# Two-layer graph transformer on one core: order of routing, unit loads and late slots in the expert stages

### Which function is being tuned?

```python
xn = _layernorm(x)
x = x + L0_gnn(xn, edges) + L0_mix(xn)
x = x + L0_ffn(_layernorm(x))          # 8 experts, top 2, 768 -> 192 -> 384 -> 768
xn = _layernorm(x)
x = x + L1_gnn(xn, edges) + L1_mix(xn) # mixer: h = layernorm(xn); qkv = h @ w_qkv; ...
x = x + L1_ffn(_layernorm(x))          # 8 experts, top 2, 768 -> 1152 -> 768
# both expert networks, in words of the code:
for e in range(NE):
    h = gelu(x @ W1[e] + b1[e])        # L0 has a second hidden layer
    y = h @ W2[e] + b2[e]
    out = out + gate[..., e:e + 1] * y # gate is 0 for experts that were not chosen
```

### Which lines change?

In both expert networks VectorE writes the slots' node numbers before it forms the late slots' gates, and copies the transposed gates after slot 0's split rather than before the first weight splits; TensorE waits for them one turn later. The late slots' one-hot matrices and the split of the output bias move from behind the last turn into the last turns. TensorE does the six first bias products in one group, then the six products of the first late slot, and the other bias products in two pairs. For the first network, the mixer's unit U_MIX1 is loaded once the last expert unit of its place is done with, and split on ScalarE and VectorE around the last late slot; the ScalarE half of unit U_MIX1 + 1 moves behind the meeting of the engines, into the mixer's first tile. ScalarE's store of a slot's rows and the loads of the output bias are issued after the first part of a turn's first layer instead of after its last.

```diff
@@ -575,6 +575,7 @@
         UNIT_AT = [unit_places(n) for n in range(2)]
 
 
+        LAST_IN_FIRST = max(u for u, at_u in enumerate(UNIT_AT[0]) if at_u[0] == 0)
         FIRST = [3, RING]
 
 
@@ -897,9 +898,12 @@
 
             expert_loads(0, [by_unit(a["L0_ffn_W1"], 0, 0), by_unit(a["L0_ffn_W2"], 0, 1), by_unit(a["L0_ffn_W3"], 0, 2)])
 
+            sp.wait_ge(e_lo[0], RAWS + LAST_IN_FIRST + 1)
+            load(Unit(U_MIX1), chunks(a["L1_mix_w_qkv"])[:, :, wcols(0)])
             sp.wait_ge(e_lo[0], RAWS + SPLITS[0])
-
-            with sp.Fori(0, 3) as i:
+            load(Unit(U_MIX1 + 1), chunks(a["L1_mix_w_qkv"])[:, :, wcols(1)])
+
+            with sp.Fori(1, 3) as i:
                 for c in range(2):
                     load(Unit(U_MIX1 + c, i, 2), chunks(a["L1_mix_w_qkv"])[:, :, ds((2 * i + c) * WCOL, WCOL)])
             for c in range(2):
@@ -1287,20 +1291,19 @@
                             if l == 0 and j == NEXT_AFTER[n] and v + 1 < XSLOTS:
                                 transposed_hi(0, v + 1)
                             high()
-                        if i == 0 and 0 < turn <= STORED:
-                            rows_out(turn - 1)
-                        if i == 0 and turn == STORED:
-                            act.wait_ge(cleared, 16 + n + 1)
-                            for row in (0, EXPERTS, LOW_ROW):
-                                act.dma_start(out_b_f[row:row + EXPERTS, :], out_bias).then_inc(gate_in, 16)
+                            if i == 0 and j == 0 and 0 < turn <= STORED:
+                                rows_out(turn - 1)
+                            if i == 0 and j == 0 and turn == STORED:
+                                act.wait_ge(cleared, 16 + n + 1)
+                                for row in (0, EXPERTS, LOW_ROW):
+                                    act.dma_start(out_b_f[row:row + EXPERTS, :], out_bias).then_inc(gate_in, 16)
                     if turn == -1:
                         for _ in range(RING - FIRST[n]):
                             high()
+                if n == 0:
+                    act.wait_ge(e_used[0], LAST_IN_FIRST + 1)
+                    unit_hi(U_MIX1)
                 late_out(XSLOTS - 1)
-                if n == 0:
-                    act.wait_ge(e_used[0], SPLITS[0])
-                    for c in range(2):
-                        unit_hi(U_MIX1 + c)
 
             experts(0, a["L0_ffn_Wg"], a["L0_ffn_bg"], a["L0_ffn_b3"], [a["L0_ffn_b1"], a["L0_ffn_b2"]])
             end_phase(act, "act", 3)
@@ -1315,6 +1318,8 @@
                 act.activation(std[:, t:t + 1], mv[:, t, 1:2], ACT.Sqrt, bias=eps_col[:, :])
                 act.activation(std2[:, t:t + 1], mv[:, t, 1:2], ACT.Sqrt, bias=eps2_col[:, :], scale=1.0 + EPS).then_inc(ln_std, 1)
                 tile_hi(TR_MIX_IN, t)
+                if t == 0:
+                    unit_hi(U_MIX1 + 1)
             for n, (rows, start) in enumerate(((Q, PR_Q), (K, PR_K))):
                 unit_hi(U_MIX1 + 2 + 2 * n)
                 for t in range(TILES):
@@ -1974,8 +1979,14 @@
                 order.wait()
                 vec.tensor_tensor(comb_s[:, :, EXPERTS:2 * EXPERTS], comb[:, :, :], f32(comb_s[:, :, 0:EXPERTS]), ALU.subtract).then_inc(comb_ready, 1)
                 flat_gate = gate[:, :, :].rearrange("p t k -> p (t k)")
+                order.step(vec.tensor_scalar(stored_f, slot_f, float(STORED), None, ALU.is_lt))
+                order.wait()
+                order.step(vec.tensor_tensor(place[:, :], place_f[:, :], stored_f, ALU.mult))
+                order.wait()
+                vec.wait_ge(routes_full, 2 * n + 1)
+                vec.tensor_copy(slot_node, ps[:, INVERSE_BANK, 0:XSLOTS]).then_inc(placed, 1)
+                order.step(vec.tensor_copy(late_node, ps[:, INVERSE_BANK, STORED:XSLOTS]))
                 order.step(vec.tensor_reduce(flat_gate, gate_of[:, :, :, :].rearrange("p t k e -> p (t k) e"), AX.X, ALU.add))
-                order.step(vec.tensor_scalar(stored_f, slot_f, float(STORED), None, ALU.is_lt))
                 order.wait()
                 for i in range(LATE):
                     ins = vec.scalar_tensor_tensor(late_gate[:, :, i], slot_f, float(STORED + i), flat_gate, ALU.is_equal, ALU.mult)
@@ -1983,22 +1994,12 @@
                         order.step(ins)
                     else:
                         ins.then_inc(comb_ready, 1)
-                order.step(vec.tensor_tensor(place[:, :], place_f[:, :], stored_f, ALU.mult))
-                order.wait()
                 vec.wait_ge(comb_ready, 2 * (n + 1))
                 order.step(vec.tensor_tensor(flat_gate, flat_gate, stored_f, ALU.mult))
                 order.wait()
-                vec.wait_ge(routes_full, 2 * n + 1)
-                order.step(vec.tensor_copy(late_node, ps[:, INVERSE_BANK, STORED:XSLOTS]))
-                order.wait()
-                vec.tensor_copy(slot_node, ps[:, INVERSE_BANK, 0:XSLOTS]).then_inc(placed, 1)
                 hots = [P, XSLOTS, P]
                 vec.tensor_tensor(slot_hot[:, :, :], slot_expert_f[:, :].unsqueeze(2).broadcast_to(hots),
                                   iota_p[:, :].unsqueeze(2).broadcast_to(hots), ALU.is_equal).then_inc(in_b_ready, 1)
-                vec.wait_ge(routes_full, 2 * (n + 1))
-                vec.tensor_copy(combT[:, 0:FULL * P], ps[0:STACK, COMB_BANKS[n][0], 0:FULL * P]).then_inc(combT_ready, 1)
-                vec.tensor_copy(combT[:, FULL * P:COLS], ps[0:STACK, COMB_BANKS[n][1], 0:P]).then_inc(combT_ready, 1)
-                vec.tensor_copy(gate_row, ps[:, COMB_BANKS[n][1], P:P + LATE]).then_inc(combT_ready, 1)
                 last = len(LAYERS[n]) - 1
                 lows = groups = 0
                 turn = turns(n)[0]
@@ -2034,6 +2035,21 @@
                         hi, lo = late_rows[i]
                         vec.scalar_tensor_tensor(lo[:, cols], ps[:, bank, 0:width], gate_row[:, i:i + 1], f32(hi[:, cols]), ALU.mult, ALU.subtract).then_inc(y_used[n], 1)
 
+                def late_matrices():
+
+                    for i in range(LATE):
+                        v = STORED + i
+                        vec.wait_ge(masks, 2 + 9 * n + 7 + i + 1)
+                        vec.tensor_tensor(late_row[v % 2], slot_in[v % 2][:, 0:COLS], late_node[:, i:i + 1].broadcast_to([P, COLS]), ALU.is_equal).then_inc(in_b_ready, 1)
+
+                def late_biases():
+
+                    vec.wait_ge(gate_in, 16 * 5 * (n + 1))
+                    order.step(vec.tensor_copy(out_b, out_b_f))
+                    order.wait()
+                    low_rows = slice(LOW_ROW, STACK)
+                    vec.tensor_tensor(out_b[low_rows, :], out_b_f[low_rows, :], f32(out_b[low_rows, :]), ALU.subtract).then_inc(in_b_ready, 1)
+
                 def output(v):
 
                     if v >= 2:
@@ -2045,14 +2061,23 @@
                 for _ in range(FIRST_LO[n]):
                     low()
                 transposed_lo(0, 0)
+                vec.wait_ge(routes_full, 2 * (n + 1))
+                vec.tensor_copy(combT[:, 0:FULL * P], ps[0:STACK, COMB_BANKS[n][0], 0:FULL * P]).then_inc(combT_ready, 1)
+                vec.tensor_copy(combT[:, FULL * P:COLS], ps[0:STACK, COMB_BANKS[n][1], 0:P]).then_inc(combT_ready, 1)
+                vec.tensor_copy(gate_row, ps[:, COMB_BANKS[n][1], P:P + LATE]).then_inc(combT_ready, 1)
                 for turn in turns(n):
+                    if n == 1 and turn > STORED:
+                        late_matrices()
                     for l, v in visits(n, turn):
                         if l > 0:
                             transposed_lo(l, v)
                     if 0 < turn <= STORED:
                         output(turn - 1)
+                        if n == 0 and turn == STORED:
+                            late_matrices()
                     elif turn > STORED:
                         late_out(turn - 1)
+                        late_biases()
                     if turn > turns(n)[0]:
                         low()
                     lows_left = sum(parts(n, l) for l, _ in visits(n, turn)) - 1
@@ -2066,20 +2091,12 @@
                     if turn == -1:
                         for _ in range(RING - FIRST_LO[n]):
                             low()
-                for i in range(LATE):
-                    v = STORED + i
-                    vec.wait_ge(masks, 2 + 9 * n + 7 + i + 1)
-                    vec.tensor_tensor(late_row[v % 2], slot_in[v % 2][:, 0:COLS], late_node[:, i:i + 1].broadcast_to([P, COLS]), ALU.is_equal).then_inc(in_b_ready, 1)
-                vec.wait_ge(gate_in, 16 * 5 * (n + 1))
-                order.step(vec.tensor_copy(out_b, out_b_f))
-                order.wait()
-                low_rows = slice(LOW_ROW, STACK)
-                vec.tensor_tensor(out_b[low_rows, :], out_b_f[low_rows, :], f32(out_b[low_rows, :]), ALU.subtract).then_inc(in_b_ready, 1)
                 if n == 1:
                     for t in range(FULL - 1):
                         expert_sums(1, t)
```

(12 more changed lines are left out.)

### What does the profiler show before the change?

One profiled execution on the slowest core, in us unless ns is written; L12 is line 12 of the kernel. 1 busy time (PEld: TensorE's weight loads), 2 busy tenths in 40 slices (PEclk: granted clock), 3 DMA queues, 4 the chain that ended last, 5 costly groups with the idle time before them and its releaser, 6 DMA issues. The chain is left out here.

```text
span 2289.1 us, 32546 instructions
## 1 busy us (share of the span) xinstructions
PE 2105.3 (92%) x12886; PEld 2033.5 (89%) x12886; DVE 1433.6 (63%) x2327; ACT 926.2 (40%) x1228; POOL 441.1 (19%) x244
## 2 busy tenths in 40 slices
PE   6998999999999999999969969878899868999998
PEld 6898999998999999999959959777888868999998
DVE  7655555555763233333369975266995687888888
ACT  2342255555341111111137822214622334777773
POOL 1674200000301433434012122200000001110102
PEclk9999999999999999999979989998999987999999
DMA  3222233333330211110059951201112036999997
GB/s 108 43 50 64 90 115 120 132 120 122 125 130 33 83 42 42 42 63 21 15 181 340 337 189 62 69 14 47 65 57 96 15 119 255 359 361 379 369 369 259
DMA packets 116755, 314.82 MB, mean 138 GB/s; under 512 B 14170, under 2 KB 82810, under 8 KB 101373
## 3 DMA queue, kind: packets, MB, share of 16 engines
q1 hardware_dynamic: 98346, 269.60, 32.9%
q0 software_dynamic: 6880, 21.37, 3.1%
q10 hardware_dynamic: 11378, 21.78, 2.8%
HBM read 278.32 MB, written 34.30 MB: 137 GB/s over the span
## 5 line engine op out<-in xcount | busy, mean ns | idle before, releaser
L717 PE MATMUL banks<-weight_hi,xt_hi 128*128 128x384 f32 (+2 forms) x2208 | 739.0, 335 | 43.9 <-DVE xt_lo L1518 22.4
L720 PE MATMUL banks<-weight_lo,xt_hi 128*128 128x384 f32 (+2 forms) x2208 | 723.0, 327 | 0.0
L721 PE MATMUL banks<-weight_hi,xt_lo 128*128 128x384 f32 (+2 forms) x2208 | 722.3, 327 | 0.0
L717 PEld LDWEIGHTS banks<-weight_hi,xt_hi 128*128 128x128 f32 x2208 | 423.3, 192 | 55.7 <-issue 23.9
L720 PEld LDWEIGHTS banks<-weight_lo,xt_hi 128*128 128x128 f32 x2208 | 423.1, 192 | 0.4 <-issue 0.2
L721 PEld LDWEIGHTS banks<-weight_hi,xt_lo 128*128 128x128 f32 x2208 | 422.3, 191 | 0.0
L2015 DVE TENSOR_TENSOR weight_lo<-weight_raw,weight_hi 128x2304 fp32r<-128x2304 f32 (+2 forms) x153 | 339.5, 2239 | 47.5 <-ACT weight_hi L1243 47.1
L1243 ACT ACTIVATE weight_hi<-weight_raw 128x2304 fp32r<-128x2304 f32 (+2 forms) x153 | 286.8, 1883 | 89.5 <-DMA weight_raw<-L_ffn_w_in 57.5
L924 POOL TENSOR_TENSOR weight_hi<-weight_raw,columns 128x2304 fp32r<-128x2304 f32 x20 | 80.6, 4028 | 690.1 <-DMA weight_raw<-L_gnn_root_in 322.8
L1746 DVE TENSOR_TENSOR held_lo<-banks,held_hi 128x384 fp32r<-128x384 f32 x80 | 44.6, 557 | 213.0 <-ACT held_hi L1170 213.0
L2676 PE MATMUL banks<-held_hi,a_rel 128*128 128x384 f32 (+1 forms) x550 | 171.5, 340 | 2.8 <-ACT a_rel L1185 2.8
(11 more groups left out here) (447 smaller groups left out, 3634.0 us busy)
## 6 DMA issues: line engine op xcount, KB each, us to landing
weight_raw<-L_ffn_w_in SPq DMA_DIRECT2D x102, 1152.0 KB, 7.3
weight_raw<-L_gnn_W_in SPq DMA_DIRECT2D x32, 1152.0 KB
weight_raw<-L_ffn_W_in SPq DMA_DIRECT2D x17, 1152.0 KB, 10.6
products<-bias_rows SPq DMA_DIRECT2D x80, 192.0 KB, 1.9
slot_out<-bias_rows ACTq DMA_DIRECT2D x30, 384.0 KB, 8.3
weight_raw<-L_ffn_W_in SPq DMA_DIRECT2D x17, 576.0 KB
product_back<-products SPq DMA_DIRECT2D x10, 960.0 KB, 4.6
weight_raw<-L_mix_w_qkv_in SPq DMA_DIRECT2D x6, 1152.0 KB
```

The lines of the kernel that those rows point to most:

```text
L717: ins = pe.matmul(dst, s[0], m[0], start=start, stop=False)
L720: pe.matmul(dst, s[0], m[1], start=False, stop=False)
L721: return pe.matmul(dst, s[1], m[0], start=False, stop=stop)
```

### How fast was the old version?

| | |
|---|---|
| time, median of 3 runs | 2298.26 us (2295.58 to 2299.2) |
| the profiled execution: its own time, its span | 2290.91 us, 2289.1 us |
| TensorE busy | 2105.3 us, 92% of the span |
| VectorE (DVE) busy | 1433.6 us, 63% |
| ScalarE (ACT) busy | 926.2 us, 40% |
| GpSimd (POOL) busy | 441.1 us, 19% |
| mean granted TensorE clock | 0.969 |
| DMA | 314.82 MB, mean 138 GB/s |
| expert network of the first block, from first gather to mixer | about 1179 to 1348 us |
| expert network of the second block, from first gather | about 1894 us to the end |

### What did the forecast say?

TensorE, busy 92% of the span, was taken as the bound, so only its waits could pay. Gains of 0.7 + 7.6 + 2.1 + 2.8 = 13.2 us turn 2298.26 into 2285.0 us, range 2279.5 to 2291.0.

### What happened to the run time?

Run time stayed within half a per cent, down by 0.38%.

The changed kernel took 2288.68 us (median of 6 runs, 2286.41 to 2289.82), the kernel before 2298.07 us in the same comparison. The ratio is 0.9962, 95% interval 0.9949 to 0.9975: 5.7 to 11.7 us less. Timed again in the experiments it took 2290.68 against 2297.53 us, ratio 0.9969 (0.9959 to 0.9979).

What follows compares the result with a forecast made beforehand.

Steps and rivals of the forecast that it cites:

- idle time: VectorE's tail at the end: matrices (1.55 us) and bias split (about 1.5 us) go into gaps, so the tail shrinks.
- First routes: Routes of the first expert layer: VectorE is free in time, only the earlier node numbers count; 0.7 us gained.
- Second routes: Routes of the second expert layer: slot 0's split goes ahead of two weight splits, first product starts sooner; 2.1 us.
- Behind the first network: First layer to mixer: without ScalarE's late split the phase ends with the late products near 1343, not 1348.1; 5.1 us.
- The mixer's first tiles: Mixer's start: VectorE's half of the first unit (2.56 us) leaves the chain that paces these tiles; 2.5 us.
- The end: Last late matmuls: grouping bias products leaves three groups instead of ten, and VectorE's tail shrinks too; 2.8 us.
- The rival named in the prediction: Early load and gathers share nearly full DMA, moved VectorE work delays splits: 3 us stay, 2295 us; same 0.05.

### Why was the prediction right in its range and wrong in its parts?

The prediction was 2285.0 us, range 2279.5 to 2291.0, faster with 0.93; measured were 2288.68 us, 9.4 us less than before (interval 5.7 to 11.7). The sign and the range held. Of the 13.2 us forecast, two traces of the changed kernel show 3.8 and 4.7 in the stretches that were changed, and the second comparison, at 2290.68 us, lies just inside the range. That the range held is in part luck: the stretches delivered about a third of the sum, and nothing in the forecast accounts for what the medians gained beyond them.

The main cause of the gain is that two things left the path behind the first network together: ScalarE's split of a mixer unit whose load came late, and TensorE's changes of shape in the late products. This stretch and the mixer's first tiles hold 3.7 and 3.3 us of the 3.8 and 4.7 found. With the mixer's part alone (one unit of its weights loaded early and split around the last late slot) the kernel took 2291.17 us against 2296.61 (ratio 0.9983), and in its trace the meeting of the engines came 4.4 us sooner; with the grouping of the bias products alone it took 2296.04 (ratio 0.9995), nothing measurable; with the grouping taken out of the changed kernel it took 2296.26, 5.6 us more than with it. Of these 5.6 the late products account for 1.9 and 2.7 us, by their length in the traces. Each part uncovers the other: as long as the late load ends the phase, faster products only wait for it.

The largest part of the shortfall comes from the one-hot matrices, which the forecast had put into "idle time". That is the step that failed: it was read from gaps, without asking when a gap begins, what ends it and what comes right behind it. VectorE works in order, so what stands in its queue ahead of the split of slot 16's hidden rows delays that split.

- In the first network the gap was real (2.50 us in the kernel before, ended by ScalarE's half of a weight unit), and with the matrices and the bias split moved alone the matrices fitted in: TensorE's wait stayed at 2.80 us. They need GpSimd's row of indices, though, which waits for the store of slot 13, and beside the mixer's early load that store took 7.3 us instead of 5.0 to 5.2. In the whole change VectorE waited 3.01 us for the row, and TensorE's wait grew from 2.80 to 4.78 and 4.64 us in two traces.
- In the second network the kernel before had a gap of 2.06 us, ended by ScalarE's halves of the hidden rows. In the changed kernel it was gone in one trace and down to about 0.8 us in the other (by estimate, from the end of VectorE's weight split to that of ScalarE's first halves), and the matrices (1.55 us) stood ahead of the split: TensorE's wait grew from 2.03 to 4.17 us in one trace and 2.71 in the other, and in both about 3 us of the last layer ran at half clock, so that it took 11.3 and 11.6 us instead of 10.0.

With the matrices moved behind the splits the waits were 2.80 and 2.24 us again, and the kernel took 2286.77 us, 3.9 less than the changed kernel beside it.

Point by point:

- First routes, forecast 0.7 us gained, 0.6 to 0.9 lost. The node numbers did come 0.7 us earlier, but GpSimd's preparation of the gather made no headway while VectorE formed its mask from two SBUF operands: it ended 0.90 us behind the mask's end in either order, and took 1.02 us with VectorE held still. So the gain was void. That the product came even later goes with the weight loads, which started 2.7 us sooner beside the gather: the rows then took 3.9 to 4.4 us from the end of the preparation to their landing instead of 2.9 to 3.8. These loads were not moved alone.
- Second routes, forecast 2.1 us, measured 1.3 and 1.6. The mechanism was right (the split of slot 0 no longer stands behind two weight splits). The rows, forecast 0.5 us earlier, came 0.4 to 0.7 us later, since the mask that holds up the gather now began 0.7 us later and the numbers only 0.13 us sooner.
- Behind the first network, forecast 5.1 us, measured 2.8 and 2.4. The 5.1 were read to 1343 us; the last late product of the kernel before ended at 1343.8, and the mixer's part alone gave 4.4. What the grouping saves in this network (late products 10.4 us instead of 12.3) was not in the sum at all. The matrices and, in the last layer, half clock (5.2 and 5.7 us instead of 3.7) took back the rest; with the matrices behind the splits and the old routing in the first network the stretch was 5.7 us shorter than before.
- The mixer's first tiles, forecast 2.5 us. At the first product it was 2.3 us; at the last tile's split 0.9. With the mixer's part alone it was 2.5 at the last tile too, so the price was right for that part. The difference goes with the clock. In that kernel the half clock of the tiles' start ended 12.7 us behind the meeting of the engines, in the changed kernel 15.1 and 15.3; the last tile's split stood 36.9, 38.5 and 38.6 us behind it. Over all eight traces with the mixer's part the two stand in the same order, 13.8 to 14.9 us and 37.6 to 38.4 in the other five. TensorE's windows, for the mixer's part alone and for the whole change:

```profile
1349.90:1360.10 10.20, 4.62 (x16) 0.50 0.36 129
1360.20:1363.90 3.70, 2.39 (x17) 1.00 0.00 0
...
1353.70:1363.90 10.20, 6.96 (x23) 0.50 0.16 64
1364.00:1366.00 2.00, 0.94 (x8) 1.00 0.00 0
```

- The end, forecast 2.8 us. The late products did shrink by 2.7 us, from 12.3 to 9.6; the longer wait ahead of the last layer (2.1 and 0.7 us) and its half clock (1.3 and 1.6 us) ate it: last transposes to VectorE's last sum 27.2 and 26.0 us, before 26.6.

The stretches show less than the medians do. One reason is that the profiled execution of the kernel before was 7 us faster than its kernel's median. One source of that is the clock, the term that was not in the sum: in the traces of kernels with the old order of late products, 4 of 14 such sequences ran at a granted clock of 0.78 to 0.88 and took 13.9 to 15.3 us instead of 12.3; in the traces of kernels with groups, all 14 ran at 1.00. The trace of the kernel before had none of the slow ones, so it flatters that kernel by at most some 1.5 us (3 + 3 + 3 + 1.6 us over 14, twice per kernel, by estimate; in the first network ScalarE's split hides part of it). Four against none is weak evidence, and the rest of the difference was not traced to a stretch.

The rival named in the prediction, that the early load delays others and moved VectorE work delays the last splits, was right in both of these, at a smaller price than the 10 us it was given. Its third part, gathers that compete for the DMA, is not shown to cost anything: with ScalarE's store put back to its old place, which starts the second network's gathers 4.3 us later, the kernel took 2289.83 us, 0.9 less than the changed one.

### What carries over to other kernels?

An idle gap of an in-order engine is free only if what the moved work needs is there when the gap begins, and if the work also ends before the gap's releaser; ask what that engine does next and who waits for it, and ask again with the rest of the change in place. A part that is worth nothing alone can be worth the most in company, so take parts out of the finished change as well as trying them alone: the grouping measured 0.6 us one way and 5.6 the other. The matrices behind the last splits make a better version of this change: 2286.8 us, and 2285.8 and 2285.5 in two variants that cannot be told from it.

### What did the runs show that was not expected?

- GpSimd's preparation of an indirect gather (1.02 us alone) made no visible headway during a VectorE tensor_tensor with both inputs in SBUF: 2.38 or 3.20 us, in each of the 13 traces in which the first gather meets the mask ending 0.86 to 0.90 us behind it. Forming the mask before the routes, which would free the gather, was not tried.
- Matmuls that change between 40 and 128 rows of stationary operand cost 0.36 us per round trip, at full clock (three matmuls in 0.88 us, 0.17 us each without the change).
- TensorE's clock can fall without a wait: in late products of alternating shapes it was granted 0.78 over 15.3 us in which the engine was busy throughout by the profile, whose ends of matmuls are modelled. The Trainium skill, page "TensorE: Matmul & The Clock Gate", section "A second HAM failure mode: psum-queue depth-cycling", tells of a kernel whose clock falls through short idles between groups of matmuls; whether that is at work here is open. The grouped order never showed it in 14 sequences, but the kernel with only the grouping taken out ran both of its sequences at 1.00.
- The same wait was followed by either clock: behind 2.80 to 2.82 us ahead of the last layer of the first network, five traces ran that layer at 1.00 (3.6 to 3.7 us) and five with a fall (5.1 to 6.4 us). So the wait alone does not decide the clock.
